# Two small reductions for four pairwise maxima, and a later start of the bias steps, in a transformer block on eight cores

**Profiler page.** How to read it: one execution, slowest core, us unless ns; L and a number is a source line. 1 busy time by engine, 2 the same in 40 slices (tenths; PEclk the granted TensorE clock), 3 DMA queues, 4 the chain that set the end, 5 groups by cost and what they waited for, 6 DMA issues and landing times.

```text
span 2937.7 us, 37395 instructions; the slowest of 8 cores (2925.1 to 2937.7 us)
## 1 busy us (share of the span) xinstructions
PE 2605.2 (89%) x12552; PEld 1248.1 (42%) x12552; DVE 642.3 (22%) x1044; ACT 770.2 (26%) x1282; POOL 476.1 (16%) x436
## 2 busy tenths in 40 slices
PE   3447898999999898986989999989997999998996
PEld 2223544444453535452434444434443444443443
DVE  5743242424243343432100000001110000000111
ACT  4571435161616253442111111110001111110000
POOL 2242302121211212010001111110011111110010
PEclk9758999999999999997989999999998999999998
DMA  4113202020202112004233333334544344333553
GB/s 131 58 58 94 81 6 87 1 87 4 84 22 66 40 47 63 18 1 143 86 115 144 143 151 157 151 118 165 181 157 153 146 157 156 144 144 121 185 179 117
DMA packets 64491, 305.61 MB, mean 104 GB/s; under 512 B 7732, under 2 KB 7860, under 8 KB 40632
## 3 DMA queue, kind: packets, MB, share of 16 engines
q1 hardware_dynamic: 55096, 286.45, 27.7%
q10 hardware_dynamic: 9216, 16.78, 1.8%
HBM read 294.81 MB, written 8.39 MB: 103 GB/s over the span
## 4 chain that ended last, share of the span: by engine, by line
PE 85%; DMA 4%; POOL 3%; issue 3%; DVE 3%; ACT 1%; SPq 0%; ACTq 0%; DVEq 0%; POOLq 0%
PE pg L921 15%; PE pu L939 15%; PE pg L994 8%; PE pu L994 8%; PE pp L476 6%; PE ppC L476 6%; PE pp L608 4%; PE po L801 4%; PE ppC L668 4%; PE ppD L676 3%; PE pst L343 3%; PE pp L650 2%; PE ppC L608 2%; POOL sqb L538 2%; PE ppR L497 1%
## 5 line engine op out<-in xcount | busy, mean ns | idle before, releaser
L921 PE MATMUL pg<-xnfm,wstage 128*128 128x512 bf16 x2048 | 466.2, 381 | 19.7 <-ACT sgp L930 12.7
L939 PE MATMUL pu<-xnfm,wstage 128*128 128x512 bf16 x2048 | 464.6, 380 | 3.1 <-DMA wstage<-ubp 3.1
L951 POOL TENSOR_TENSOR hfm<-sgp,sup 128x512 bf16<-128x512 f32 x128 | 161.8, 1264 | 996.4 <-ACT sup L947 996.4
L921 PEld LDWEIGHTS pg<-xnfm,wstage 128*128 128x128 bf16 x2048 | 200.9, 98 | 265.4 <-issue 26.4
L939 PEld LDWEIGHTS pu<-xnfm,wstage 128*128 128x128 bf16 x2048 | 200.7, 98 | 246.2 <-issue 5.9
L930 ACT ACTIVATE sgp<-pg,gsc_sb 128x512 f32<-128x512 f32 x128 | 87.9, 687 | 618.8 <-PE pg L921 345.0
L994 PE MATMUL pg<-wstage,hfm 128*128 128x512 bf16 x1024 | 232.2, 384 | 16.2 <-DMA wstage<-dwp 16.2
L661 ACT ACTIVATE ebig<-pp,biasc 128x512 bf16<-128x512 f32 x344 | 228.5, 686 | 30.5 <-PE pp L650 26.1
L994 PE MATMUL pu<-wstage,hfm 128*128 128x512 bf16 x1024 | 227.7, 379 | 0.0
L971 DVE CAST hsr<-phs 1x512 bf16<-1x512 f32 x2 | 1.4, 679 | 914.0 <-PE phs L960 914.0
L668 PE MATMUL ppC<-ebig,v 128*128 128x512 bf16 x448 | 169.6, 379 | 26.9 <-ACT ebig L661 26.8
(11 more groups left out here) (105 smaller groups left out, 2317.8 us busy)
## 6 DMA issues: line engine op xcount, KB each, us to landing
wstage<-gbp SPq DMA_DIRECT2D x64, 1024.0 KB, 5.2
wstage<-ubp SPq DMA_DIRECT2D x64, 1024.0 KB, 7.2
wstage<-dwp SPq DMA_DIRECT2D x32, 2048.0 KB, 8.9
wf<-wip SPq DMA_DIRECT2D x192, 256.0 KB, 2.9
xt<-xb SPq DMA_DIRECT2D x16, 1024.0 KB, 9.1
wof<-wop SPq DMA_DIRECT2D x8, 2048.0 KB, 10.0
xst<-xb ACTq DMA_DIRECT2D x32, 256.0 KB, 5.2
out<-out_acc ACTq DMA_DIRECT2D x32, 256.0 KB, 2.6
```

Source lines behind the costliest of these rows:

```text
L921: m = prog.op(T, lambda e, h=hc, i2=ic2, p=par, t=tg, s=psl: e.matmul(pg[s][:, :], gb2[p][:, h * 256 + i2 * 128: h * 256 + i2 * 128 + 128] ...
L939: m = prog.op(T, lambda e, h=hc, i2=ic2, p=par, t=tg, s=psl: e.matmul(pu[s][:, :], ub2[p][:, h * 256 + i2 * 128: h * 256 + i2 * 128 + 128] ...
L951: gh = prog.op(G, lambda e, i=ic: e.tensor_mul(hfm[:, i * 512:(i + 1) * 512], sgp[:, :], sup[:, :]), waits=[(Sc, a2), (Sc, a1), (T, h_free)])
```

**Old kernel.**

| what | value |
|---|---|
| time, median of 2 runs | 2938.17 us (2937.43 to 2938.9) |
| the profiled execution's own time | 2939.25 us |
| its span | 2937.7 us |
| busy: TensorE | 2605.2 us (89%) |
| busy: VectorE / ScalarE / GpSimd | 642.3 / 770.2 / 476.1 us |
| attention stage, 255 to 1340 us | TensorE busy 994.7 us of 1085, granted clock 0.97 |

**Computes.**

```python
def attn(X, ln_w, ln_b, W_in, W_out):            # 16 heads of 128
    Xn = layernorm(X) * ln_w + ln_b
    Q, K, V = split(Xn @ W_in)                   # per head
    Q, K = rope(Q), rope(K)                      # first 64 channels only
    scores = Q @ K.T / sqrt(128)
    ctx = softmax(scores) @ V
    return ctx @ W_out + X
def ffn(h, ...):
    g, u = h @ dequant(gate).T, h @ dequant(up).T
    return (silu(g) * u) @ dequant(down).T
xn = layernorm(x)                                # x is 4 x 2048 x 2048, f32
x = x + attn(xn, ...) + ffn(xn, ...)
```

**Patch.** The last step of a head takes the maximum of two and of four numbers with one reduction each; before it had four pairwise maxima, each waiting for the one before. And no step is put behind V tiles 0 and 1, so that the steps stand behind tiles 2 to 12.

```diff
-                                c1 = prog.op(V, lambda e: e.tensor_max(scr1[0:1, 6:7], scr1[0:1, 0:1],
-                                                                       scr1[0:1, 1:2]), waits=[(V, rd_last)])
-                                c2 = prog.op(V, lambda e: e.tensor_max(scr1[0:1, 7:8], scr1[0:1, 2:3],
-                                                                       scr1[0:1, 3:4]), waits=[(V, c1)])
-                                c3 = prog.op(V, lambda e: e.tensor_max(scr1[0:1, 7:8], scr1[0:1, 7:8],
-                                                                       scr1[0:1, 4:5]), waits=[(V, c2)])
-                                c4 = prog.op(V, lambda e: e.tensor_max(scr1[0:1, 7:8], scr1[0:1, 7:8],
-                                                                       scr1[0:1, 5:6]), waits=[(V, c3)])
+                                c1 = prog.op(V, lambda e: e.reduce_max(scr1[0:1, 6:7], scr1[0:1, 0:2],
+                                                                       axis=AX.X), waits=[(V, rd_last)])
+                                c4 = prog.op(V, lambda e: e.reduce_max(scr1[0:1, 7:8], scr1[0:1, 2:6],
+                                                                       axis=AX.X), waits=[(V, c1)])
                                 c5 = prog.op(V, lambda e: e.tensor_add(scr1[0:1, 6:7], scr1[0:1, 6:7],
                                                                        scr1[0:1, 7:8]), waits=[(V, c4)])
...
                 tile_i += 1
-                for _ in range(2):
-                    if bi < len(bsteps):
-                        bsteps[bi]()
-                        bi += 1
+                if tb >= 2:
+                    for _ in range(2):
+                        if bi < len(bsteps):
+                            bsteps[bi]()
+                            bi += 1
```

**Estimate beforehand.** The prediction took TensorE to bound the attention stage. From 2938.2 us it subtracted 8.2 us for two fewer chain operations per head and 1 us for the groups' first heads, giving about 2929 us, range 2920 to 2940.

**Outcome.** The edit saved 0.86% of the run time.

The changed kernel takes 2913.19 us (median of seven runs, 2911.05 to 2916.27) against 2938.02 us for the kernel before (median of eight runs). The ratio is 0.9914, with a 95% interval of 0.9903 to 0.9926: 0.86% faster, about 25 us. Runs in which one die ran at a lower clock than the other throughout are left out of every number here. The prediction had the direction, but only a third of the gain: 9 us forecast, 25 us measured, and 2929 us with a range of 2920 to 2940 us doesn't hold the measured time.

What follows compares the result with a forecast made beforehand.

Steps and rivals of the forecast that it cites:

- Each tiny reduction costs one link of 0.25 us: Softmax-bias chain on VectorE: reductions cost the same as one-element operations, so two fewer save 0.51 us per head, 8.2 us.
- the feared case: Softmax-bias chain: a tiny reduction costs 0.68 us like 512 elements, adding 8.6 us, 2947 us; no chance of its own.
- The later start of the bias steps counts as nothing: V projection: weaving moved from tiles 0 to 10 to tiles 2 to 12 was counted as no gain.
- the wait for the squares: Attention stage: TensorE waits twice per head for the GpSimd square, 17.0 us over 32, forecast to stay.
- At most one link more is saved in a group's first head than in its second: First head of each group: at most a third 0.25 us operation falls behind the GpSimd square, 2 us over 8 heads.
- The sum held waits only: Whole kernel: 2938.2 - 8.2 - 1, about 2929 us, with the savings in TensorE's wait for the softmax bias.

**Why the prediction had the direction and a third of the gain.**

The main cause of the measured gain of 25 us is the pair of small reductions, which shorten TensorE's wait for the softmax bias, and this pays twice: 12 us of waiting, and 10.1 us because TensorE's clock then falls less. With the reductions alone the ratio to the kernel before was 0.9913; with the later start of the bias steps alone it was 0.9997 (0.9986 to 1.0008). Below, the bias matmul is the small matmul that spreads the bias of a head, a link is one operation of the chain on VectorE that it waits for, and the V matmuls are those of the V projection.

- **Each tiny reduction costs one link of 0.25 us.** This was right. Reductions of two and four elements lasted 0.14 us and started 0.25 us apart, so the feared case in which they cost as much as those of 512 elements (0.68 us) didn't occur.
- **The later start of the bias steps counts as nothing.** This was right: 2938.72 us with it alone against 2939.6 us without, and in the changed kernel the wait for the squares stayed at 17.2 us.
- **At most one link more is saved in a group's first head than in its second.** This term was mis-sized. In the first head a GpSimd square runs beside the chain. Before, the first maximum, with two inputs from SBUF, was held until the square ended, and five links followed. After, both reductions ran beside the square, only the addition was held (0.67 us), and one link followed. That is four links saved, 1.0 us instead of 0.76 us at most, and two in the second head: 1.5 us per group, 12 us over eight, against the 9 us of the prediction. The wait for the bias fell from 37.2 to 25.2 us, which is the same 12 us.
- **The sum held waits only.** This is the step that failed. The prediction let the time of TensorE's own matmuls stay as it was, without a reason. With the 12 us of waits alone the sum would have been 2926 us, still in the stated range; what lies beyond is the clock. Before, each idle piece of 3.56 us on the core compared brought 6.8 us of granted clock 0.50 (1.2 GHz). They began while TensorE still idled, and in them 11 V matmuls ran in 2 us where 19 run at 2.4 GHz. After, the idle piece is 2.55 us, and the clock falls in five of the eight groups, in four of them for 3.4 us only. The 2,048 V matmuls went from 262.3 to 252.2 us: 10.1 us that no wait shows. That the idle piece is the cause was shown by filling it with 12 useless matmuls in the kernel before: the bias matmul came no earlier, the clock stayed at 1.00, the V matmuls took 241.9 us, and the kernel took 2917.56 us instead of 2939.6 us.

Waits, V matmuls and the bias matmul itself (from 7.2 to 6.3 us, the clock again) are 12.0 + 10.1 + 0.9 = 23.0 us of the 25. The other 2 us aren't isolated. They lie ahead of the feed-forward stage: its first sum over the activations started 25.0 us earlier on the mean of the eight cores, and from there to the end it took 1412.3 to 1417.4 us before and 1412.7 to 1415.3 us after. Why the same wait of 2.55 us is followed by low clock in some groups and not in others is open.

The hint was in the profile before. The mean granted clock of the attention stage was 0.97 in a stretch where TensorE was busy 92% of the time; a look at short windows around one wait would have shown 0.50 behind it.

**What to carry to other kernels.**

When TensorE idles a few microseconds in one piece, look at the granted clock in short windows behind the piece, and add the slow matmuls to the price of the wait: here about 2.5 us per group (20.4 us over eight) on top of the 3.56 us of the wait. A wait that can't be shortened may be filled with matmuls whose result isn't used, if they end before it does; this gave 22 us to the kernel before and, as far as the traces show, about 8 us more to the changed one. In a chain of tiny VectorE operations beside GpSimd work, count the links that come behind the last held operation, not all the links.

**What the runs showed of the hardware.**

The return on a shortened idle piece isn't proportional. From 3.56 to 2.55 us the V matmuls lost 10.1 us of their surplus of 20.4, because the clock fell in fewer groups and for half as long; with the piece cut to 0.97 us by filling, all of it. The waits of 0.5 to 1.1 us elsewhere in the same groups left the clock at 1.00.

The clock can fall before the idle piece has ended: the first matmul behind it then starts at 1.2 GHz at once (0.50 from 716.5 us on, the bias matmul at 717.51).

Useless TensorE work made the kernel faster: 96 more matmuls, 22 us less.
